# A graph and expert kernel: sorting over 128 partitions, one right side for two products, other expert sizes

### What does this kernel compute?

```
x = x + graph0(norm(x), src, dst) + attention0(norm(x))   # edges and 1250 self loops
x = x + experts0(norm(x))                                 # top 1 of 8, relu, hidden 512
x = x + graph1(norm(x), src, dst, edge attributes) + attention1(norm(x))
x = x + experts1(norm(x))                                 # top 2 of 8, silu(g)*u, hidden 1024
```

### What was edited?

Edges lie over 128 partitions: 64 partitions hold the first 313 of each 625 edges and 64 the last 313, and the edge that is in both is sent to spare rows ahead of the records. There are 323 columns of 128 for layer 0 (324 places, batches of 4, 81 batches) and 313 for layer 1. The turned one-hots and the running counts are neighbours in one tile, so one product gives both the matches and the counted places, into alternating PSUM tiles; the second part of the place is added with a second product, two batches behind. In the sums of messages the 8 weights are copied behind the 512 columns, and each quarter is two products of 260 columns. The second experts have other slot counts, no fixed first expert, and their slots in DRAM are cleared in an earlier stage; their first weights are loaded when the order is known. The writes are divided anew between the stages (112 in the sort, 12 in the norm, 147, 52; then 50, 7, 90, 10, 156).

```diff
-BATCH = 5
+PAIR = 2 * E // P
+ER = -(-PAIR // 2)
+BATCH = 4
-SENT_WHILE_RANKING = 130
+SENT_WHILE_RANKING = 112
...
+def halves(v, cols=slice(0, ER)):
+    lo, hi = cols.start, cols.stop
+    pairs = v.rearrange("(k s) -> k s", s=PAIR) if len(v.shape) == 1 else v.rearrange("(k s) c -> k s c", s=PAIR)
+    return ((slice(0, P // 2), pairs[:, lo:hi]), (slice(P // 2, P), pairs[:, PAIR - ER + lo:PAIR - ER + hi]))
...
+        both = s.sb("both", [TR, 2, BATCH + 1, P + 2 * NT], BF16)
+        row_hot_t = both[:, :, 0:BATCH, 0:P]
+        snap_hi, snap_lo = both[:, :, :, P:P + NT], both[:, :, :, P + NT:P + 2 * NT]
...
                 def same(n):
+                    b = n % 2
                     pe.wait_ge(turned_kept, n + 1)
-                    if n:
-                        pe.wait_ge(before_made, n)
+                    pe.wait_ge(snap_split, n + 2)
+                    if n >= 2:
+                        pe.wait_ge(placed, n - 1)
                     for j in range(BATCH):
-                        last = nc.tensor.matmul(same_p[:, j, 0:TR], row_hot_t[:, n % 2, j], row_hot_t[:, n % 2, j],
-                                                start=True, stop=True, skip_group_check=True)
+                        last = nc.tensor.matmul(both_p[b][:, j, 0:P + 2 * NT], row_hot_t[:, b, j], both[:, b, j],
+                                                start=(j % 2 == 0), stop=False, skip_group_check=True)
                 def order_edges(n):
                     for j in range(BATCH):
-                        nc.tensor.matmul(rank_p[:, j], row_hot_t[:, b, j], snap[:, b, j].rearrange("p k a -> p (k a)"),
-                                         start=(j == 0), stop=False, skip_group_check=True)
-                        last = nc.tensor.matmul(rank_p[:, j, NT:2 * NT], before[:, b, j], tile_hot[:, n * BATCH + j, :],
-                                                start=False, stop=True, skip_group_check=True)
+                        last = nc.tensor.matmul(both_p[b][:, j, P + NT:P + 2 * NT], before[:, b, j],
+                                                tile_hot[:, n * BATCH + j, :], start=False, stop=True, skip_group_check=True)
...
                 for n in range(n_batches):
                     act.wait_ge(turned, n + 1)
                     if n >= 2:
-                        act.wait_ge(ranked, n - 1)
+                        act.wait_ge(same_done, n - 1)
...
-                for n in range(n_batches):
-                    count(n)
-                    same(n)
+                for n in range(n_batches + 2):
+                    if n < n_batches:
+                        count(n)
+                    if 0 < n <= n_batches:
+                        same(n - 1)
                     if n + 1 < n_batches:
                         turn(n + 1)
-                    if n:
-                        order_edges(n - 1)
+                    if n > 1:
+                        order_edges(n - 2)
...
+                    rows.arrived(act, n)
+                    nc.scalar.copy(rows.rows(n)[:, :, D:W], wts[:, g].rearrange("p (q h) -> p q h", q=Q)).then_inc(behind, 1)
...
-                        nc.tensor.matmul(sum_p[b][0:TR, 0:D], hot[:, b, q], rows.rows(n)[:, q, 0:D], start=(q == 0),
-                                         stop=(q == Q - 1))
-                        last = nc.tensor.matmul(sum_p[b][0:TR, D:W], hot[:, b, q], wts[:, g, q * H:(q + 1) * H],
-                                                start=(q == 0), stop=(q == Q - 1))
+                        for k in range(2):
+                            last = nc.tensor.matmul(sum_p[b][0:TR, k * 512:k * 512 + half], hot[:, b, q],
+                                                    rows.rows(n)[:, q, k * half:(k + 1) * half], start=(q == 0), stop=(q == Q - 1))
...
-CAPS = {1: [256, 256, 256, 224, 192, 192, 160, 128], 2: [512, 512, 448, 384, 360, 336, 324, 324]}
+CAPS = {1: [256, 256, 256, 224, 192, 192, 160, 128], 2: [512, 400, 366, 336, 324, 312, 303, 264]}
...
+                if fixed_first:
+                    load_weights(sp, 0, 0)
+                else:
+                    sp.wait_ge(turns_made, 1)
+                    load_weights(sp, nc.sync.value_load(turn_i[0:1, 0:1], min_val=0, max_val=n_exp - 1), 0)
```

More of the change, by code:

```diff
@@ L177, in settle @@
             pool.wait_ge(self.landed[b], 16 * ((self.columns + 1 - b) // 2))
[L180 to L181 removed]
+SENT0, T1N = ER + -(-N // P), ER
+T0 = -(-SENT0 // BATCH) * BATCH
+SENT_WHILE_RANKING = 112
 def sort_edges(nc, m, x, src, dst, rec0_dram, rec1_dram, send0):
@@ L188, in sort_edges @@
     n_batches = T // BATCH
-    CH = 6
+    CH = 3
     NCHUNK = n_batches // CH
-    BY_ACT = 2
+    BY_ACT = 4
     with Stage(nc, "sort") as s:
[L193 to L201, removed]
-        hist = s.sb("hist", [TR, NT])
[L203 to L207, removed]
+        key_i = s.sb("key_i", [P, T], I32)
+        other_i = s.sb("other_i", [P, T], I32)
+        key = s.sb("key", [P, T])
+        tile_of = s.sb("tile_of", [P, T])
+        row_b = s.sb("row_b", [P, T], BF16)
+        tile_hot = s.sb("tile_hot", [P, T, NT], BF16)
+        row_hot = s.sb("row_hot", [P, T, TR], BF16)
+        both = s.sb("both", [TR, 2, BATCH + 1, P + 2 * NT], BF16)
+        row_hot_t = both[:, :, 0:BATCH, 0:P]
+        snap_hi, snap_lo = both[:, :, :, P:P + NT], both[:, :, :, P + NT:P + 2 * NT]
+        before = s.sb("before", [P, 2, BATCH, P], BF16)
+        hist = s.sb("hist", [TR, NT])
+        sizes_i = s.sb("sizes_i", [P, NT], I32)
+        sizes = s.sb("sizes", [P, NT])
+        zrow = s.sb("zrow", [P, NT])
+        starts = s.sb("starts", [P, NT])
+        base = s.sb("base", [P, NT])
         g_iota_i = s.sb("g_iota_i", [1, G0], I32)
@@ L247, in _ @@
             def _(sp):
[L248 to L251, removed]
+                for part, edges in halves(dst):
+                    sp.dma_start(key_i[part, 0:ER], edges).then_inc(keys_in, 16)
+                for part, edges in halves(src):
+                    sp.dma_start(other_i[part, 0:ER], edges).then_inc(others_in, 16)
+                    sp.dma_start(src_i[part], edges).then_inc(others_in, 16)
                 sp.wait_ge(pads_made, 1)
@@ L281, in tiles, with padded_sizes @@
                     o.link(nc.vector.tensor_scalar(out, out, -WHOLE, None, ALU.add))
[L283 to L289, removed]
+                def padded_sizes(of, n, o):
+                    o.link(nc.vector.tensor_scalar(sizes[0:n], of, float(GROUP - 1), None, ALU.add))
+                    o.link(nc.vector.tensor_copy(sizes_i[0:n], sizes[0:n]))
+                    o.link(nc.vector.tensor_scalar(sizes_i[0:n], sizes_i[0:n], 9, None, ALU.arith_shift_right))
+                    o.link(nc.vector.tensor_copy(sizes[0:n], sizes_i[0:n]))
+                    o.link(nc.vector.tensor_tensor_scan(starts[0:n], sizes[0:n], zrow[0:n], 0.0, ALU.add, ALU.add))
+                    o.link(nc.vector.tensor_tensor(starts[0:n], starts[0:n], sizes[0:n], ALU.subtract))
                 def group_tiles(tile_row, groups, o):
@@ L329, in _ @@
                 dve.wait_ge(sums_done, 1)
-                padded_sizes(sums_p[:, 1], o)
-                o.link(nc.vector.scalar_tensor_tensor(out=base[:], in0=starts[:], scalar=float(GROUP), in1=sums_p[:, 0],
+                padded_sizes(sums_p[0:TR, 1], TR, o)
+                first = base[0:TR]
+                o.link(nc.vector.scalar_tensor_tensor(out=first, in0=starts[0:TR], scalar=float(GROUP), in1=sums_p[0:TR, 0],
                                                       op0=ALU.mult, op1=ALU.add))
-                o.link(nc.vector.tensor_copy(snap[:, 1, BATCH, 0], base[:]))
-                nc.vector.tensor_tensor(snap[:, 1, BATCH, 1], base[:], snap[:, 1, BATCH, 0],
+                o.link(nc.vector.tensor_scalar(first, first, float(P), None, ALU.add))
+                o.link(nc.vector.tensor_copy(snap_hi[:, 1, BATCH], first))
+                nc.vector.tensor_tensor(snap_lo[:, 1, BATCH], first, snap_hi[:, 1, BATCH],
                                         ALU.subtract).then_inc(snap_split, 1)
@@ L393, in by_tile @@
                     elif n == 34:
+                        o1.link(nc.vector.tensor_scalar(place1_f[:], place1_f[:], m.iota_col[:, 0:1], None, ALU.max))
                         o1.link(nc.vector.tensor_copy(m.place1[:], place1_f[:]))
-                for n in range(n_batches):
-                    split(n)
-                    earlier(n)
-                    if n:
-                        pick(n - 1)
+                for n in range(n_batches + 2):
+                    if n < n_batches:
+                        split(n)
+                    if 0 < n <= n_batches:
+                        earlier(n - 1)
+                    if n > 1:
+                        pick(n - 2)
                     by_tile(n)
-                pick(n_batches - 1)
             @block.scalar
@@ L1659, in edge_sums @@
         hot_made, msg_made, summed, added = s.sem("hot_made"), s.sem("msg_made"), s.sem("summed"), s.sem("added")
```

(68 more changed lines are left out.)

161 lines of the change are left out of this document (83 added, 78 removed).

### What does the profiler show before the change?

One profiled execution on the slowest core, in us unless ns is written; L12 is line 12 of the kernel. 1 busy time (PEld: TensorE's weight loads), 2 busy tenths in 40 slices (PEclk: granted clock), 3 DMA queues, 4 the chain that ended last, 5 costly groups with the idle time before them and its releaser, 6 DMA issues. The chain is left out here.

```text
span 3928.0 us, 42398 instructions
## 1 busy us (share of the span) xinstructions
PE 3346.3 (85%) x12635; PEld 1865.5 (47%) x12636; DVE 2234.4 (57%) x3266; ACT 1547.0 (39%) x4448; POOL 2012.8 (51%) x1871
## 2 busy tenths in 40 slices
PE   7888987999919999546795899999999973999994
PEld 7885433444405554434673344444444442445552
DVE  7762255999958877611313788888888831010111
ACT  3121105999920010211320777777777751000000
POOL 2777776777646777766677444444444402000002
PEclk9998998999959999678897999999999995999997
DMA  3002027888857777266211433333333406222422
GB/s 88 3 3 45 3 49 204 243 237 239 207 137 214 224 213 212 50 199 208 41 10 20 133 96 93 90 95 96 91 91 96 93 8 248 104 92 81 158 78 86
DMA packets 230715, 459.60 MB, mean 117 GB/s; under 512 B 93166, under 2 KB 103494, under 8 KB 230298
## 3 DMA queue, kind: packets, MB, share of 16 engines
q0 software_dynamic: 119360, 302.91, 29.6%
q1 hardware_dynamic: 108569, 150.40, 11.8%
q10 hardware_dynamic: 2624, 4.26, 0.3%
HBM read 408.05 MB, written 48.61 MB: 116 GB/s over the span
## 5 line engine op out<-in xcount | busy, mean ns | idle before, releaser
L2827 PE MATMUL edges_sum_p<-edges_msg,edges_hot 128*125 128x512 f32 x1408 | 627.4, 599 | 1.6 <-DVE all_XT L2685 1.6
L171 POOL DMA_INDIRECT rec<-sent_recs,sent_place x330 | 401.7, 1217 | 186.3 <-issue 101.4
L2625 POOL DMA_INDIRECT edges_rows_g<-T,edges_idx x352 | 410.7, 1167 | 153.2 <-issue 84.0
L171 POOL DMA_INDIRECT rec<-sent_recs,all_place x320 | 389.6, 1217 | 135.7 <-issue 105.6
L2827 PEld LDWEIGHTS edges_sum_p<-edges_msg,edges_hot 128*125 128x125 f32 x1408 | 257.2, 187 | 310.7 <-issue 300.3
L2161 PE MATMUL moe_up_p<-moe_xt,moe_W 128*128 128x512 f32 (+10 forms) x1280 | 395.8, 471 | 5.6 <-ACT moe_hid L2200 4.0
L2814 PE MATMUL edges_w_p<-filters_wf,edges_ht 128*128 128x512 f32 x704 | 320.3, 598 | 4.2 <-ACT edges_w_p L2755 4.2
L1503 POOL DMA_INDIRECT gat_xl<-XL,all_recs x264 | 260.9, 988 | 122.5 <-issue 78.9
L2743 ACT ACTIVATE edges_msg<-edges_msg,edges_recs 128x128 f32<-128x128 f32 x1056 | 317.7, 387 | 3.4 <-DVE edges_msg L2674 3.4
L2161 PEld LDWEIGHTS moe_up_p<-moe_xt,moe_W 128*128 128x128 f32 x1280 | 240.7, 193 | 163.4 <-issue 89.9
L2324 POOL DMA_INDIRECT all_XN<-moe_y,moe_all_fetch x10 | 12.0, 1196 | 573.2 <-issue 573.2
(11 more groups left out here) (493 smaller groups left out, 6491.6 us busy)
## 6 DMA issues: line engine op xcount, KB each, us to landing
moe_W<-in_L_ffn_W SPq DMA_DIRECT2D x16, 1024.0 KB, 8.6
moe_W<-in_L_ffn_w_gate SPq DMA_DIRECT2D x8, 2048.0 KB, 7.9
moe_W<-in_L_ffn_w_up SPq DMA_DIRECT2D x8, 2048.0 KB, 13.5
moe_W<-in_L_ffn_w_down SPq DMA_DIRECT2D x8, 2048.0 KB, 18.5
scores_rows_r<-scores_rows SPq DMA_DIRECT2D x14, 750.0 KB
moe_rows<-moe_zeros SPq DMA_DIRECT2D x1, 6400.0 KB
edges_rows_g<-T,edges_idx POOLq DMA_INDIRECT x352, 3.7
rec<-sent_recs,sent_place POOLq DMA_INDIRECT x330, 2.6
```

Source lines behind the costliest of these rows:

```text
L171: self.nc.gpsimd.indirect_dma_start(out=self.dram[:, :], out_offset=IndirectOffsetOnAxis(ap=self.place[:, j:j + 1], axis=0), in_=self.recs ...
L2625: nc.gpsimd.indirect_dma_start(out=rows_g[:, b, q, :], out_offset=None, in_=table[:, :], in_offset=IndirectOffsetOnAxis(ap=idx[:, b, q:q + ...
L2827: last = nc.tensor.matmul(sum_p[0:TR, part * 512:(part + 1) * 512], hot[:, b, q], msg[:, b, q, F1 + part * 512:F1 + (part + 1) * 512], sta ...
```

### How long did it take before?

| | |
|---|---|
| time, median of 3 | 3934.43 us (3931.31 to 3937.4) |
| profiled execution | 3929.83 us, span 3928.0 us |
| busy | PE 3346.3 us, DVE 2234.4 us, POOL 2012.8 us, ACT 1547.0 us |
| sort, ranking loop | from 64 us; last write of its block issued by POOL at 271.76 us |
| first norm, first attention | POOL writes from 282.35 us; last write issued 501.79 us, last DVE operation 505.03 us |
| node tables | POOL writes 507.24 to 589.79 us; last DVE operation 591.96 us |
| sums of messages | PE from 1182.6 us, last product 1598.46 us; POOL gathers and then 54 writes, the last at 1673.71 us; DVE ends 1664.09 us |
| first experts, second block | POOL 80 writes from 1716.27 to 1839.67 us; last DVE operation 1839.29 us |
| second attention | POOL writes from 1897.21 us |
| second experts, ranking and scatter | block from 3261 us; first weights issued 3262.28 us, row scatter 3281.88 to 3310.29 us, first product 3331.20 us |

### What was predicted before the run?

Up to 2152 us GpSimd's record writes were taken to set most stage ends, TensorE close behind. Savings of 40+31+20+3+48+8-3 = 147 us gave 3787 us, range 3750 to 3840, with 0.94 chance of faster by over 0.2%.

### Faster or slower?

The kernel now needs 3.3% less time.

The changed kernel takes 3802.95 us, the median of 4 runs (3799.78 to 3803.61), against 3934.11 us before (3931.31 to 3937.4): a ratio of 0.9665, 95% interval 0.9648 to 0.9681, and 131 us less. The profiled execution has a span of 3798.0 us.

The account below looks back on a forecast made before the run.

Parts of the forecast that it names:

- The writes cost as gathers over 128 partitions do: GpSimd's record writes: over 128 partitions assumed to cost 1.25 us each, like gathers, in place of 1.49.
- With writes at the old price: Fallback case for record writes: if they stay at 1.49 us, the kernel still takes near 3845 us.
- the first attention and the first experts as held by products: 147 writes fit in the first attention, 90 in the first experts; products hold both, so they keep their length.
- The second attention ends with its arithmetic: Second attention: ends with arithmetic at 2121 us rather than with the writes at 2152, 31 us less.
- The sums of messages give 20 us: Sums of messages: 316 gathers need 395 of 416 us; loop gives about 10 us, cheaper writes behind it 10 more.
- The experts give 48 us by slots and 8 us net by the earlier clearing: Second experts: 383 slots and one tile fewer give 48 us; earlier scatter, less later first weights, 8 us net.
- the dense pass: Second experts: an expert overflows its smaller slot count, 1630 us more, about 5420 us; chance of slower 0.05.
- The clearing costs the edge stage 3 us: Edge stage: clearing the second experts' slots there makes it 3 us longer.
- The ranking loop gives 40 us: Ranking loop in the sort: 1458 products instead of 1782, at 0.116 us; ends near 233 us instead of 273.
- the stretch from the norm to the sums and the first experts: Node tables and first experts: 3 us less together.

### Why was the prediction right?

The kernel was forecast to take 3787 us, between 3750 and 3840, and took 3803. The main cause of the 131 us is twofold. First, GpSimd's record writes, one indirect DMA for each column of edges, got cheaper: 1.187 us from 125 partitions, 0.958 us from 128. With nothing put back but the 125 partitions (the last 3 edges of each column are then left out), and the new division of the writes between the stages kept, the kernel took 3877.05 us, 74 us more; all but some 7 us of that arose in stages that write records or wait for them. Second, the second experts have 383 fewer row slots, one tile of rows fewer, and their slots are cleared earlier: with that part alone put back it took 3859.92 us, 57 us more. The two add up to 131 us.

That leaves nothing in total for the other parts, which are the shorter ranking loop, the new division of the writes and the faster sums of messages. The kernel with 125-partition writes and all else new is 58 us faster than before, which is what the experts' part is worth alone. In it the sort still ended 16.3 us earlier than before, but writes that had moved from the sort to the first attention then held that stage: its 147 writes, 135 before, took from 287 to 506 us, and the next stage began 4.6 us later than before the change. So the faster loop paid only together with the cheaper writes. Neither the old ranking loop nor the old division of the writes was put back alone, and the cheaper writes were not tried alone in the kernel before, so how the gain divides between these parts is not shown further.

Point by point:

- **The writes cost as gathers over 128 partitions do, 1.25 us from one to the next in place of 1.49.** Right: 0.958 + 0.30 = 1.26 us. The forecast took this from two kinds of DMA in the trace, gathers over 128 partitions and writes from 125, so it could not tell the kind from the number of partitions; that it came true was in part luck. Gathers over 125 partitions stood in the same trace, those of the first experts' results, and cost 1.203 us, which speaks for the number. The reason is no threshold at 128: writes of eight sizes cost 0.90 to 0.98 us where 16 divides the partitions, 0.99 us for 120 and 126, 1.31 for 124 and 2.55 for 127, and 125 cost 1.19.
- **With writes at the old price the time would be near 3845 us.** Too low: 3877 us. The forecast priced the second attention and the sums, but took the first attention and the first experts as held by products. With 147 and 90 writes at the old price these two lost 18.9 and 19.7 us.
- **The second attention ends with its arithmetic, 31 us.** Right, 32.6 us: before, the last write was issued at 2150.94 us and VectorE was done at 2121 us; after, VectorE ends last.
- **The sums of messages give 20 us, though TensorE gets a fifth faster.** Right, 19.7 us: 7 us up to the first record write, where 10 had been put, and 12 us in the writes behind. With the old products alone put back the kernel took 3810.12 us, 7 us more, as much as one wait of GpSimd for a row buffer grew. If TensorE's pace had held the loop, 35 to 45 us would have come back. The loop takes 402 us, and its gathers, 316 at 1.25 us, need 395 of them.
- **The experts give 48 us by slots and 8 us net by the earlier clearing.** Right: 49.1 and 6.4 us, and 57 us with both put back. No expert got more rows than its slots, so the dense pass that would have made the kernel slower did not come.
- **The clearing costs the edge stage 3 us.** The size was near, as the edge stage lost 4.2 us, but the cause is not shown: without the clearing in it the stage took 1113.2 us, with it 1112.1 us, and before 1107.9 us. What lengthened it stays open.
- **The ranking loop gives 40 us.** Wrong, 19.5 us: this is the step that failed. It let the loop run at 0.116 us a product from 64 us to 233 us and set that against the end of the writes at 273 us. Four things were wrong in it.
  - The baseline: before, the ranking itself held the sort, with its last pick of places at 280.6 us. This error alone hid 8 us of the next ones.
  - The price: 0.116 us was the mean of the old mix, at which TensorE was busy for 83.73 of 86 us. The new mix costs 0.093 us a product when nothing holds it up, 1.67 us a batch. That the changed kernel takes 2.15 us a batch, near the 2.09 us of the forecast, is chance.
  - The wait: TensorE no longer holds the loop, it is busy for 80.18 of 98 us. It waits for VectorE, as told below.
  - The other work of VectorE: single operations for the second layer's places delay batches. From the first pick at 67.3 us to the last at 261.2 us a batch takes 2.42 us in the mean, 0.27 x 80 = 22 us over the steady 2.15 us; before, the same kind of sum gives 9 us. One of them, a reduction of 5.67 us, leaves TensorE idle for 4.81 us.
- **What the loop is held by.** Joining matches and counts in one PSUM tile (the memory that TensorE writes its products to) saves products, but the tile is free only when VectorE has picked the places out of it. So the next product but one waits for the pick: 78 times, 33.1 us in all, and VectorE then waits 0.48 us a batch for that product. With a third tile the wait is gone, the last pick starts at 230.2 instead of 261.2 us, and the kernel takes 3774.03 us, 29 us less than the changed one.

The loop's missing 20.5 us is more than the 16 us between 3787 and 3803. Some luck took part of it back: the stretch from the norm to the sums and the first experts, put at 3 us together, gave 4.8 and 3.2 us. The other terms were off by 2 us or less each.

### What carries over to other kernels?

When one engine issues hundreds of small DMAs beside the arithmetic of many stages, look at the price of one of them for each number of partitions in the trace, and compare its end with the arithmetic's end stage by stage: a fifth off the price was worth 17 to 20 us in each of three stages here. A faster loop in one stage pays only if the work moved out of it finds room in the next ones: with dear writes the shorter ranking loop and the parts beside it paid nothing in total, while with cheap writes a loop shortened by a third tile took 29 us off the kernel. When two results are joined in one PSUM tile, ask when the slower of its two readers lets go of it; the saved instructions can come back as a wait. And do not price a loop by the mean of all its products when the change removes one kind of them, nor take the end of a block from the one engine that happens to be listed.

### What did the runs show of the hardware?

The price of issuing one of these indirect DMAs on GpSimd is hardly a matter of the number of rows: 64 rows cost 0.90 us and 128 cost 0.98 us, but 127 rows cost 2.55 us and 124 cost 1.31 us, each followed by 0.30 us before the next. Leaving one row out of 128 made the write 2.6 times as dear; leaving two out cost next to nothing. A write also landed later: in the median 2.7 us after its issue with 125 partitions and 2.1 us with 128.
